# Attention output factors: spread over partitions by DMA through DRAM instead of by TensorE

## The edit

For batches 0 to 5 the factors stay f32. GpSimd writes them to a 128x128 tile, TensorE transposes that once at the end of the slot after the batch's own, VectorE copies 32 rows of it to SBUF, and SyncE stores them (16 KB) in DRAM and loads them back with two transfers, each broadcast over 64 partitions, 512 KB each. In the next slot VectorE scales `ob` by the loaded tile, all four pairs behind the squares of the third group of heads. The matmuls and the PSUM bank of the spread are left to batches 6 and 7. The third V product goes to that bank (`m2`). VectorE's residual add moves ahead of the squares of the next slot's first group. Three constant and weight semaphores are merged or dropped, and in the last stage two adds are ordered by a chain semaphore.

```diff
--- before.py
+++ after.py
@@ -142,6 +142,9 @@
         f_rest = sb("f_rest", [P, TPB, HEADS])
         f_parts = sb("f_parts", [P, TPB, P], BF16)
         fT = sb("fT", [P, T], BF16)
+        f_wide, f_rows = sb("f_wide", [P, P]), sb("f_rows", [HEADS * TPB, P])
+        spread_f = sb("spread_f", [P, PAIRS, T])
+        f_dram = nc.dram_tensor("at_f_dram", [HEADS, T], F32).ap()
 
         sim = [bank(f"sim{i}", (P, 2, 512)) for i in range(2)]
         av = bank("av")
@@ -154,7 +157,7 @@
         X_PARTS = (0, TPB), (TPB, 3 * TPB), (3 * TPB, 5 * TPB), (5 * TPB, TILES)
         x_loaded = [sem(f"x_loaded{i}") for i in range(len(X_PARTS))]
         w_q_loaded, w_kv_loaded, w_out_loaded = sem("w_q_loaded"), sem("w_kv_loaded"), sem("w_out_loaded")
-        idle_ready, w_qk_ready = sem("idle_ready"), sem("w_qk_ready")
+        w_qk_ready = sem("w_qk_ready")
         ident_loaded, picks_loaded, consts_ready = sem("ident_loaded"), sem("picks_loaded"), sem("consts_ready")
         xn_ready, tx_done, xT_ready = sem("xn_ready"), sem("tx_done"), sem("xT_ready")
         qk_done, qk_ready = sem("qk_done"), sem("qk_ready")
@@ -166,15 +169,28 @@
         n_ready, tanh_ready, f_ready = sem("n_ready"), sem("tanh_ready"), sem("f_ready")
         fT_done, fT_ready = sem("fT_done"), sem("fT_ready")
         bc_done, on_ready = sem("bc_done"), sem("on_ready")
+        rows_done, rows_ready, f_stored, f_spread = sem("rows_done"), sem("rows_ready"), sem("f_stored"), sem("f_spread")
         out_done, x1_ready = sem("out_done"), sem("x1_ready")
         dve_chain, pool_chain = sem("dve_chain"), sem("pool_chain")
 
         x_tiles = x_in.rearrange("b t d -> (b t) d").rearrange("(a p) d -> p a d", p=P)
         xr = x_res[:, :].rearrange("p (a d) -> p a d", a=TILES)
         LAST = BATCH - 1
+        LATE = LAST - 1
 
         @block.sync
         def _(sp):
+            def spread_rows(b):
+
+                sp.wait_ge(rows_ready, b + 1)
+                sp.dma_start(f_dram.rearrange("h (t p) -> (h t) p", t=TPB), f_rows[:, :]).then_inc(f_stored, 16)
+                sp.wait_ge(f_stored, 16 * (b + 1))
+                if b:
+                    sp.wait_ge(on_ready, 4 * b)
+                for e in range(2):
+                    sp.dma_start(spread_f[e * DV:(e + 1) * DV, :, :],
+                                 f_dram.rearrange("(s e) t -> e s t", e=2)[e].partition_broadcast(DV)).then_inc(f_spread, 16)
+
             def load_x(n):
                 first, end = X_PARTS[n]
                 sp.dma_start(xr[:, first:end, :], x_tiles[:, first:end, :]).then_inc(x_loaded[n], 16)
@@ -185,6 +201,8 @@
                 load_x(n)
             sp.dma_start(w_out[:, :, :], Wout.rearrange("(s p) n -> p s n", p=P)).then_inc(w_out_loaded, 16)
             load_next(sp)
+            for b in range(LATE):
+                spread_rows(b)
 
         @block.tensor
         def _(pe):
@@ -265,8 +283,15 @@
                     last = nc.tensor.transpose(bank[:, :].bitcast(BF16)[:, t * P:(t + 1) * P], f_parts[:, t, :], ident16[:, :])
                 last.then_inc(fT_done, 1)
 
+            def transpose_rows(b, bank):
+
+                pe.wait_ge(f_ready, b + 1)
+                if b:
+                    pe.wait_ge(x1_ready, b)
+                nc.tensor.transpose(bank[:, 0:P], f_wide[:, :], ident[:, :]).then_inc(rows_done, 1)
+
             def spread(b, j, bank):
-                pe.wait_ge(fT_ready, b + 1)
+                pe.wait_ge(fT_ready, b - LATE + 1)
                 for e in range(2):
                     last = mm(bank[:, e * T:(e + 1) * T], sel[:, 2 * j + e, :], fT[:, :], start=True, stop=True)
                 last.then_inc(bc_done, 1)
@@ -279,11 +304,9 @@
                                   start=s == 0, stop=s == PAIRS - 1)
                 last.then_inc(out_done, 1)
 
-            def attend(Q, between=None):
+            def attend(Q):
                 if Q + 1 < QUADS * BATCH:
                     scores(Q + 1)
-                if between is not None:
-                    between()
                 values(Q)
 
             def slot(b):
@@ -292,40 +315,23 @@
                 if nxt:
                     pe.wait_ge(xT_ready, b + 2)
                     pe.wait_ge(qk_ready, 2 * (b + 1) + 2)
-                if old:
-                    transpose_factors(b - 2, m2)
                 if nxt:
                     project_v(b + 1, 0, m0)
-                if b > 2:
-                    pe.wait_ge(x1_ready, b - 2)
+                if old:
+                    pe.wait_ge(rows_ready, b - 1)
                 if nxt:
                     project_v(b + 1, 1, m1)
-                if old:
-                    spread(b - 2, 0, m2)
-                if nxt:
-                    pe.wait_ge(v_ready, 4 * (b + 1) + 1)
-                    project_v(b + 1, 2, m0)
+                    project_v(b + 1, 2, m2)
 
                 attend(4 * b + 1)
                 if nxt:
                     pe.wait_ge(v_ready, 4 * (b + 1) + 2)
                 norms(b - 1 if b else None, b + 1 if nxt else None, m1)
-                if old:
-                    pe.wait_ge(on_ready, 4 * (b - 2) + 1)
-                    spread(b - 2, 1, m2)
                 if nxt:
-                    pe.wait_ge(v_ready, 4 * (b + 1) + 3)
                     project_v(b + 1, 3, m0)
                 transpose_norms(b + 2, m1)
-                if old:
-                    pe.wait_ge(on_ready, 4 * (b - 2) + 2)
-                    spread(b - 2, 2, m2)
-
-                def last_spread():
-                    pe.wait_ge(on_ready, 4 * (b - 2) + 3)
-                    spread(b - 2, 3, m2)
-
-                attend(4 * b + 2, last_spread if old else None)
+
+                attend(4 * b + 2)
                 if far:
                     pe.wait_ge(v_ready, 4 * (b + 1) + 4)
                     transpose_x(b + 2, m0)
@@ -337,9 +343,11 @@
                 if far:
                     project_qk(b + 2, 0, m0)
                     project_qk(b + 2, 1, m2)
-
-
-            pe.wait_ge(idle_ready, 1)
+                if 0 < b <= LATE:
+                    transpose_rows(b - 1, m1)
+
+
+            pe.wait_ge(consts_ready, 1)
             for _ in range(3):
                 mm(av[:, :], idle[:, 0:P], idle[:, :], start=True, stop=True)
             pe.wait_ge(ident_loaded, 16)
@@ -366,7 +374,7 @@
             pe.wait_ge(v_ready, 4)
             project_qk(1, 1, m2)
             pe.wait_ge(qk_ready, 4)
-            pe.wait_ge(consts_ready, 3)
+            pe.wait_ge(consts_ready, 5)
             pe.wait_ge(w_out_loaded, 16)
             for b in range(BATCH):
                 slot(b)
@@ -480,9 +488,9 @@
                 nc.scalar.copy(squares[:, :], bank[:, 0:T]).then_inc(ns_copied, 1)
 
             def copy_fT(b, bank):
-                act.wait_ge(fT_done, b + 1)
-                if b:
-                    act.wait_ge(bc_done, 4 * b)
+                act.wait_ge(fT_done, b - LATE + 1)
+                if b > LATE:
+                    act.wait_ge(bc_done, 4 * (b - LATE))
                 nc.scalar.copy(fT[:, :], bank[:, :].bitcast(BF16)[:, 0:T]).then_inc(fT_ready, 1)
 
             def attend(Q):
@@ -493,12 +501,10 @@
             def slot(b):
                 nxt, far = b + 1 <= LAST, b + 2 <= LAST
                 attend(4 * b)
-                if b > 1:
-                    copy_fT(b - 2, m2)
                 if nxt:
                     copy_v(b + 1, 0, m0)
                     copy_v(b + 1, 1, m1)
-                    copy_v(b + 1, 2, m0)
+                    copy_v(b + 1, 2, m2)
                 attend(4 * b + 1)
                 copy_norms(b + 2, m1)
                 if nxt:
@@ -615,9 +621,22 @@
                     v.tensor_tensor(r, sim[half][:, :, :], r, ALU.mult).then_inc(attn_ready, 1)
 
             def scale_ob(b, j, bank):
-                dve.wait_ge(bc_done, 4 * b + j + 1)
+                dve.wait_ge(bc_done, 4 * (b - LATE) + j + 1)
                 o = ob[b % 3][:, 2 * j:2 * j + 2, :]
                 v.tensor_tensor(o, o, bank[:, :].rearrange("p (g t) -> p g t", g=2), ALU.mult).then_inc(on_ready, 1)
+
+            def scale_ob_by_rows(b, j):
+
+                dve.wait_ge(f_spread, 32 * (b + 1))
+                o = ob[b % 3][:, 2 * j:2 * j + 2, :]
+                v.tensor_tensor(o, o, spread_f[:, 2 * j:2 * j + 2, :], ALU.mult).then_inc(on_ready, 1)
+
+            def copy_rows(b, bank):
+
+                dve.wait_ge(rows_done, b + 1)
+                if b:
+                    dve.wait_ge(f_stored, 16 * b)
+                v.tensor_copy(f_rows[:, :], bank[0:HEADS * TPB, 0:P]).then_inc(rows_ready, 1)
 
             def residual(b, bank):
                 dve.wait_ge(out_done, b + 1)
@@ -635,30 +654,31 @@
                     scale_v(b, 1)
                 if far:
                     normalize_x(b + 2)
-                if old:
-                    scale_ob(b - 2, 0, m2)
                 if nxt:
                     reduce_v(b + 1, 0)
                 attend(4 * b + 1)
                 if b == LAST:
```

(46 more changed lines are left out.)

## The computation

```python
q = split_heads(tokens @ Wq, HEADS)          # 16 heads, DK 16
kv = split_heads(tokens @ Wkv, HEADS)
k, v = (kv[..., :DK], kv[..., DK:])          # DV 64
q, k, v = (l2norm(q), l2norm(k), l2norm(v))
sim = jnp.einsum('bhid,bhjd->bhij', q, k)
attn = jnp.square(jax.nn.relu(sim))
out = jnp.einsum('bhij,bhjd->bhid', attn, v)
out = tanh_norm(out)                         # tanh(n) * out / n, n the norm over 64 features
b, h, n, d = out.shape
out = out.transpose(0, 2, 1, 3).reshape(b, n, h * d)
return out @ Wout
```

## Baseline

| | |
|---|---|
| median of 3 runs | 411.88 us (409.53 to 414.63) |
| profiled execution | span 409.3 us |
| PE (TensorE) busy | 352.8 us, 86% |
| DVE (VectorE) busy | 281.7 us, 69% |
| ACT (ScalarE) busy | 234.2 us, 57% |
| POOL (GpSimd) busy | 179.6 us, 44% |
| L620, scaling of `ob`, DVE | 28 times, 19.0 us, mean 679 ns |
| mean DMA over the span | 44 GB/s |

### One profiled run, no edit

The page is one execution under the profiler, slowest core; times in us unless marked ns, Lnnn a source line. Parts: engine busy times, 40 slices in busy tenths (PEclk is TensorE's granted clock), DMA queues, the critical chain, the costliest instruction groups (busy, mean ns, idle before and its releaser), DMA issues.

```text
span 409.3 us, 6888 instructions
## 1 busy us (share of the span) xinstructions
PE 352.8 (86%) x2435; PEld 218.8 (53%) x2435; DVE 281.7 (69%) x675; ACT 234.2 (57%) x417; POOL 179.6 (44%) x337
## 2 busy tenths in 40 slices
PE   6959999899999999999888989797886687999940
PEld 3434545466574755747464756363633353788830
DVE  4795776775958579485985377789887964455633
ACT  2767787858759497585537334959756540333310
POOL 4002736647183562897561402500029004777750
PEclk8789999999999999999999999999997667999995
DMA  8500000000000000000000001900010001354346
GB/s 226 132 2 0 2 0 2 2 0 2 2 0 2 2 0 2 2 2 0 2 2 0 1 2 29 339 16 1 2 56 0 0 24 50 105 155 143 113 136 210
DMA packets 18035, 18.07 MB, mean 44 GB/s; under 512 B 2937, under 2 KB 14234, under 8 KB 17746
## 3 DMA queue, kind: packets, MB, share of 16 engines
q1 hardware_dynamic: 14930, 12.91, 10.5%
q0 software_dynamic: 1440, 2.90, 2.7%
q10 hardware_dynamic: 1632, 1.84, 1.3%
HBM read 12.12 MB, written 5.62 MB: 43 GB/s over the span
## 4 chain that ended last, share of the span: by engine, by line
PE 59%; DVE 16%; ACT 12%; issue 5%; DMA 4%; POOL 3%; POOLq 0%; ACTq 0%; DVEq 0%
PE at_av L258 9%; PE at_sim L241 8%; PE at_misc L278 6%; PE mo_y L2026 5%; PE at_misc L207 5%; PE mo_h L2014 4%; PE at_misc L202 3%; DVE at_attn L615 3%; PE at_misc L222 3%; ACT at_attn L462 2%; PE at_misc L271 1%; ACT at_sq_v L440 1%; PE mi_yf L1059 1%; PE at_sim L1059 1%; DVE ah_lm_stats L1121 1%
## 5 line engine op out<-in xcount | busy, mean ns | idle before, releaser
L615 DVE TENSOR_TENSOR at_attn<-at_sim,at_attn 128x1024 f32<-128x1024 f32 x64 | 75.3, 1218 | 41.7 <-ACT at_attn L462 41.4
L462 ACT ACTIVATE at_attn<-at_sim 128x1024 f32<-128x1024 f32 x64 | 62.2, 1029 | 36.6 <-PE at_sim L241 36.2
L258 PE MATMUL at_av<-at_attn,at_v_raw 128*64 128x256 f32 x512 | 63.9, 393 | 0.4 <-DVE at_v_raw L606 0.4
L766 POOL TENSOR_TENSOR at_osq<-at_ob 128x512 f32<-128x512 f32 x32 | 35.1, 1100 | 66.0 <-ACT at_ob L470 65.3
L258 PEld LDWEIGHTS at_av<-at_attn,at_v_raw 128*64 128x64 f32 x512 | 34.6, 139 | 24.9 <-issue 8.0
L241 PE MATMUL at_sim<-at_q,at_k 32*128 32x256 f32 x512 | 39.9, 402 | 4.9 <-DVE at_attn L615 4.9
L2065 ACT ACTIVATE mo_hT<-mo_h,mo_b 128x320 f32<-128x320 f32 x32 | 16.2, 527 | 37.4 <-PE mo_h L2014 23.3
L207 PE MATMUL at_misc<-at_w_kv,at_xnT 128*128 128x512 f32 x64 | 34.1, 633 | 2.4 <-ACT at_sq_v L440 2.2
L241 PEld LDWEIGHTS at_sim<-at_q,at_k 32*128 32x128 f32 x512 | 24.6, 184 | 19.1 <-issue 9.3
L278 PE MATMUL at_misc<-at_w_out,at_ob 128*128 128x128 f32 x256 | 30.1, 276 | 0.0
L278 PEld LDWEIGHTS at_misc<-at_w_out,at_ob 128*128 128x128 f32 x256 | 29.3, 192 | 1.2 <-issue 1.2
(11 more groups left out here) (307 smaller groups left out, 688.2 us busy)
## 6 DMA issues: line engine op xcount, KB each, us to landing
mo_w<-in_L_ffn_w SPq DMA_DIRECT2D x16, 256.0 KB, 3.0
mo_answers<-mo_zero SPq DMA_DIRECT2D x2, 1024.0 KB, 9.3
mo_got<-mo_answers SPq DMA_DIRECT2D x6, 256.0 KB, 4.0
mo_rows<-ro_rows SPq DMA_DIRECT2D x4, 276.0 KB, 2.2
at_w_kv<-in_L_attn_Wkv ACTq DMA_DIRECT2D x1, 640.0 KB, 4.9
x_res<-in_L_attn_tokens SPq DMA_DIRECT2D x2, 256.0 KB, 6.3
at_w_out<-in_L_attn_Wout SPq DMA_DIRECT2D x1, 512.0 KB, 9.3
mo_b<-in_L_ffn_b SPq DMA_DIRECT2D x1, 512.0 KB, 5.2
```

Source lines behind the costliest of these rows:

```text
L258: last = mm(av[e * DV:(e + 1) * DV, half * T:(half + 1) * T], v_raw[b % 2][:, j, h * DV:(h + 1) * DV], attn[(2 * Q + half) % 4][:, e, j, : ...
L462: nc.scalar.activation(attn[n % 4][:, :, :, :].rearrange("p e j t -> p e (j t)"), sim[half][:, :, :], ACT.Relu).then_inc(relu_ready, 1)
L615: v.tensor_tensor(r, sim[half][:, :, :], r, ALU.mult).then_inc(attn_ready, 1)
L766: g.tensor_tensor(osq[b % 2][:, 2 * n:2 * n + 2, :], o, o, ALU.mult).then_inc(osq_ready, 1)
```

## Forecast, written ahead of the run

The prediction took TensorE to set the pace: about 1.0 us earlier output per batch, 5 to 6 us over six batches, less one wait of 2 to 3 us, so 2 to 4 us gained. Forecast 408.5 us, range 399 to 424.

## Measured

Change in run time: +0.72%.

The changed kernel takes 414.78 us (median of 20 runs, 409.92 to 418.54), the kernel before 409.89 us (20 runs, 407.79 to 415.81). The ratio is 1.0072, with a 95% interval of 1.0045 to 1.0098: slower, by about 3 us. (The ratio leaves out runs over 1.5% above the fastest of their kernel, six of the 20 after the change; the medians hold them and lie 4.9 us apart.) The profiled execution has a span of 412.4 us beside 409.3.

A forecast was written before the change was run, and what follows sets the result against it.

The forecast's parts named there:

- TensorE sets the pace: In the 25 us windows where the change acts, TensorE is busy 24.64 us, VectorE 17.94 and ScalarE 17.83.
- 2.1 us a slot are taken off it and 0.3 added: Per batch TensorE loses four spreads, bf16 transposes and the third V product's wait, about 2.1 us; one f32 transpose adds 0.3.
- other engines leave 1.0 of that: ScalarE and VectorE run nearly unbroken, so output comes only about 1.0 us earlier per batch; six batches give 5 to 6.
- One wait, in slot 1, of 2 to 3 us: In slot 1 the first factors come only behind ScalarE's last copies, so TensorE waits once to transpose them, 2 to 3 us.
- The price of the wait: TensorE's single wait for the factors, in slot 1, was put at 2 to 3 us.
- The transfers fit: In slot 1, rows ready near 123.3 us, wanted near 133; store about 2 us, writes 3 to 5, 1.5 to 2 spare.
- The rival that was given most room: Broadcast takes 10 us, not 5; VectorE stands 3 to 4 us in six slots, about 428 us; slower by over 2%: 0.22.
- The sum: Six batches give 5 to 6 us, slot 1's wait takes 2 to 3: 2 to 4 us gained, more if VectorE waits less.

## Afterwards

### Why the prediction was wrong

The prediction forecast 408.5 us, a gain of 2 to 4 us, and the kernel lost 3. The step that failed is the readiness of the factors: the prediction let TensorE wait for them once, in slot 1, and it waited in each of slots 1 to 6. The main cause is **the wait of TensorE for the factors at the end of each slot**: 3.14 us in slot 1, 1.33 us in each of slots 2 to 5, 3.35 us in slot 6, and half the clock behind the two long ones. With a constant tile transposed in place of the factors, so that nothing was waited for, a slot fell from 24.82 to 23.40 us and the kernel took 0.986 times the time before. With GpSimd computing the factors one instruction earlier, all else as in the change, it took 0.986 times as well.

Point by point:

- **TensorE sets the pace; 2.1 us a slot are taken off it and 0.3 added, and other engines leave 1.0 of that: right on the pace, wrong on the two sizes.** It did set the pace before (24.64 of 25 us busy, at full clock). With no wait at the transpose the slot was 1.35 us shorter than before (24.75 to 23.40), and TensorE was busy for 23.33 us of it and waited for nobody in slots 2 to 5. So ScalarE and VectorE held nothing back. What was put too high is the work taken off: TensorE's busy time fell by 1.06 us (24.39 to 23.33 a slot), and the wait of about 0.36 us ahead of the third V product went. The forecast of 1.0 came near 1.35 because the two errors went against each other. The freed bank alone gave 1.0 us in slots 0 and 1 together.
- **One wait, in slot 1, of 2 to 3 us: here the prediction failed.** It said that TensorE, now transposing the factors at the end of the slot, waits for them once, and so took them as ready in every later slot; there it waited 1.33 us in each of slots 2 to 5 and 3.35 in slot 6. In the trace of before they ended 0.6 us ahead of the point where the transpose would go (the first product of the factors ran from 146.06 to 146.31, the projection of q and k ended at 146.94). That slack belongs to the old order, in which GpSimd was further ahead of TensorE and made the product with nobody beside it. Both changed:
  - *TensorE comes sooner, GpSimd does not.* GpSimd's inverse norms need the last sum of V. From the squares of the third group of heads to the inverse norms it is 5.88 us before (131.07 to 136.95) and 5.75 after (133.47 to 139.22): VectorE, which now does three of its four scalings of `ob` ahead of that sum, did two there before, with short waits for TensorE's spreads between. TensorE, rid of the spreads, went from the same squares to the output projection in 6.50 us and not 7.26. So the inverse norms began 1.38 us ahead of the output projection before, and 0.75 us ahead after (139.22 and 139.97); the first step of them took 0.82 us in place of 0.52, beside a scaling of VectorE. That alone used up the slack. No run put the scalings back alone, so their part in it is read from the traces and not shown.
  - *The product of the factors takes 1.23 us in place of 0.25.* It starts while VectorE multiplies V by the key factors, with both operands in SBUF, and ends 0.1 us behind that (123.39 to 124.94, and 123.81 to 125.04). Before the change another small instruction had stood there: the rest of the bf16 split (1.23 us at 121.90, beside VectorE's product of 121.81 to 123.03), and there was room for it: the split ended at 123.72, and TensorE came to its transposes at 125.08. The Trainium skill says in "SBUF — State Buffer", section "SBUF: two separate sides", that the port pair which VectorE and GpSimd share is an exclusive lock, held for the whole instruction, also between a VectorE operation with two SBUF inputs and a GpSimd one that reads SBUF. The trace agrees: 1.23 us beside VectorE, 0.25 us when moved ahead of it. In slot 1 it was another instruction of 128x32, the one ahead of ScalarE's tanh, that stood beside VectorE's product and took 1.23 us, at 69.84.
- **The price of the wait: undersized.** In slot 1 the wait was 3.14 us, just above the 2 to 3 forecast, but scores and values behind it took 2.09 and 3.65 us in place of 1.15 and 1.95, 2.6 us more, with the granted clock at 0.50 (1.2 GHz). With TensorE kept busy by three idle matmuls the same pieces took 1.15 and 1.95 us, though the transpose still waited 0.57 us; in device time that kernel took 1.0045 times the time before (1.0002 to 1.0089), which does not tell it from the 1.0072 of the change. The sum agrees with the run that waited for nothing: from slot 1's last projection to slot 2's output projection it took 17.06 us and not 22.81, which is 5.75 less. The wait of 3.35 us was worth less: between the output projections of slots 6 and 7 the same run took 22.02 us and not 23.44. "TensorE: Matmul & The Clock Gate" of the Trainium skill, section "What's actually happening", tells of the same two clocks, the lower one after idling.
- **The transfers fit: right, with less to spare than forecast.** The terms do not give the 1.5 to 2 us named: rows near 123.3 us, wanted near 133, a store of 2 us and loads of 3 to 5 leave 2.7 to 4.7. Measured in slot 4: the rows were there at 125.75, the store took 1.4 us, the two loads were issued from 127.17 us on, 0.6 us apart, and the slower took 7.4 us, so it landed at 135.1; VectorE wanted them at 135.74. The two loads took 8.0 us where 3 to 5 were forecast, and 0.6 us were left. VectorE did not wait for them, and with the loads cut to an eighth the slot was 24.85 us and not shorter. The rival that was given most room, late transfers at 428 us, did not come.
- **The sum.** Slots 2 to 5 gained 1.6 us each (22.83 to 21.23 from the scores at their start to the last projection of q and k) and gave 1.7 back at the transpose (1.92 to 3.59 from that projection to the next scores). So the spreads and the wait of the third V product were gone, and nothing was won: the difference to before was +1.51 us in slot 2 and +1.69 in slot 5. What is left is slot 1, where -1.89 turned to +1.51, and slot 6 with the step to slot 7, 1.3 us more: 0.9 ahead of slot 6's output projection, which waited 0.87 us for VectorE's scaling, and 0.4 behind it, where the wait of 3.35 us for the factors lies.

The main failure was one of readiness, not of cost: it held only in the old trace that the factors are there when TensorE comes for them.

### What to carry to other kernels

When a change moves a consumer to an earlier place, follow its operand back through every engine in the *new* order, also where the change touches those engines for another reason: here TensorE got through its slot sooner, the chain over VectorE and GpSimd that makes its operand did not, and an engine that had been busy for 24.64 of 25 us became one link in a loop over four. A slack of half a microsecond, read in the old trace, is no slack. Put small GpSimd instructions that others wait for ahead of the long ones, and away from VectorE's products of two SBUF tiles: moving one of them turned a loss of 0.7% into a gain of 1.4%. And a long wait of TensorE is to be priced with what comes behind it: here 3.14 us of waiting brought 2.6 us of slower matmuls.

### What the runs showed of the hardware

- A GpSimd instruction of 128x32 elements takes 0.25 us, or 1.23 us when it meets a VectorE product of 128x1024 from two SBUF tiles. The other way too: that VectorE product takes 1.22 us alone, 1.55 us when it starts beside a squaring on GpSimd, and 1.90 us when two of them stand around it.
- A wait of TensorE of 2.46 us (factors computed earlier, slot 1) was followed by a granted clock of 0.60 and 0.54 in the windows of 71 to 73 and 73 to 75 us, while 1.50 us (the same kernel, slot 6) was not. The length of the wait alone does not decide it: at the start of the kernel one of 2.01 us was followed by a projection of q and k of 1.97 us at full clock in three traces, and of 2.68 to 3.65 us, with the granted clock down to 0.50 to 0.55 in windows of 2 us, in the other four. The wait of 3.14 us cost 5.8 us in all.
- Two broadcast loads of 512 KB from 16 KB of DRAM, to 64 partitions each, land a median of 6.5 us after issue (5.0 to 7.4), and the work beside them was not longer for it: between 127.17 and 135.1 us VectorE's squares (2.36 us) and its sum of V (1.21) and TensorE's values (1.95) take what they take before the change.
